# Split weight products ahead of the first attention, weights of the next stage loaded ahead of both barriers, and the values of the first batch ahead of its scores

**Profile.** The page is one execution under the profiler, slowest core; times in us unless marked ns, Lnnn a source line. Parts: engine busy times, 40 slices in busy tenths (PEclk is TensorE's granted clock), DMA queues, the critical chain, the costliest instruction groups (busy, mean ns, idle before and its releaser), DMA issues. The chain is left out here.

```text
span 3544.4 us, 58962 instructions
## 1 busy us (share of the span) xinstructions
PE 3406.2 (96%) x22656; PEld 3074.8 (87%) x22656; DVE 2117.4 (60%) x3559; ACT 1848.5 (52%) x3543; POOL 1009.1 (28%) x916
## 2 busy tenths in 40 slices
PE   6999999999999999999999999989999999999999
PEld 4898898898898899899899889779889898888988
DVE  2587587487488488578578668644443444434442
ACT  2588488488488488578568668722222221222221
POOL 1244245145145244334334424401011120101100
PEclk8999999999999999999999999999999999999999
DMA  6432532532533433433433343221211111212101
GB/s 276 112 98 71 158 90 76 156 94 81 155 87 90 133 97 99 137 87 96 130 97 99 99 128 92 69 86 42 66 60 43 65 49 60 68 40 72 49 24 37
DMA packets 197719, 324.88 MB, mean 92 GB/s; under 512 B 22976, under 2 KB 154176, under 8 KB 195648
## 3 DMA queue, kind: packets, MB, share of 16 engines
q1 hardware_dynamic: 197440, 321.11, 30.8%
HBM read 176.31 MB, written 44.04 MB: 62 GB/s over the span
## 5 line engine op out<-in xcount | busy, mean ns | idle before, releaser
L1067 POOL TENSOR_SCALAR probs<-probs,inverse 128x1024 f32<-128x1024 f32 x512 | 575.4, 1124 | 1124.8 <-DVE inverse L984 1124.2
L988 DVE TENSOR_TENSOR pt_lo<-turn,pt_hi 128x512 fp32r<-128x512 f32 x1024 | 698.8, 684 | 79.6 <-ACT pt_hi L880 56.7
L880 ACT ACTIVATE pt_hi<-turn 128x512 fp32r<-128x512 f32 x1024 | 610.6, 596 | 139.5 <-PE turn L747 112.0
L872 ACT ACTIVATE probs<-slot,neg_max 128x1024 f32<-128x1024 f32 x512 | 569.5, 1112 | 207.5 <-DVE neg_max L978 207.5
L747 PE MATMUL turn<-tables,probs 128*128 128x128 f32 x4096 | 619.1, 274 | 44.5 <-DVE pt_lo L988 38.8
L978 DVE TENSOR_REDUCE neg_max<-slot 128x1 f32<-128x1024 f32 x512 | 618.9, 1210 | 8.8 <-PE slot L731 7.0
L747 PEld LDWEIGHTS turn<-tables,probs 128*128 128x128 f32 x4096 | 484.8, 141 | 131.6 <-POOL probs L1067 44.5
L731 PE MATMUL slot<-k_both,q_both 128*128 128x512 f32 x2048 | 559.3, 395 | 8.2 <-DMA q_both<-pt_hi 7.0
L763 PE MATMUL mix<-pt_hi,vt 128*128 128x256 f32 x2048 | 494.2, 323 | 3.5 <-DVE pt_lo L988 2.4
L763 PE MATMUL mix<-pt_lo,vt 128*128 128x256 f32 x2048 | 410.7, 282 | 0.0
L731 PEld LDWEIGHTS slot<-k_both,q_both 128*128 128x128 f32 x2048 | 352.7, 189 | 58.1 <-DMA q_both<-pt_hi 7.1
(11 more groups left out here) (144 smaller groups left out, 6425.1 us busy)
## 6 DMA issues: line engine op xcount, KB each, us to landing
q_both<-stage SPq DMA_DIRECT2D x496, 128.0 KB, 2.4
x_in<-x SPq DMA_DIRECT2D x120, 512.0 KB, 4.0
w_qk<-w_split_dram SPq DMA_DIRECT2D x64, 512.0 KB, 3.8
w_vo<-w_split_dram SPq DMA_DIRECT2D x64, 512.0 KB, 4.8
k_both<-stage SPq DMA_DIRECT2D x496, 64.0 KB, 2.0
probs<-x SPq DMA_DIRECT2D x32, 512.0 KB, 5.1
x<-probs SPq DMA_DIRECT2D x32, 512.0 KB, 5.5
y<-x SPq DMA_DIRECT2D x32, 512.0 KB, 3.6
```

The source lines that it names most:

```text
L872: nc.scalar.activation(probs[:, k, :], slot[:, r.slot(("S", i, e)), :], ACT.Exp, bias=neg_max[:, k:k + 1], accum_out=total[:, k:k + 1]).th ...
L880: nc.scalar.activation(pt_hi[:, a], turn[:, a % 2], ACT.Copy).then_inc(turn_hi, 1)
L988: nc.vector.tensor_tensor(pt_lo[:, a], turn[:, a % 2], f(pt_hi[:, a]), ALU.subtract).then_inc(turn_lo, 1)
L1067: nc.gpsimd.tensor_scalar(probs[:, k, :], probs[:, k, :], inverse[:, k:k + 1], 1.0, ALU.mult, ALU.mult).then_inc(probs_ready, 1)
```

**Timings so far.**

| what | value |
|---|---|
| time, median of 3 runs | 3546.6 us (3546.59 to 3548.01) |
| the profiled execution: its own time, its span | 3546.28 us, 3544.4 us |
| busy: PE, DVE, ACT, POOL | 96%, 60%, 52%, 28% of the span |
| PE busy in 0 to 10, 10 to 20 us | 0.00, 2.60 us |
| PE busy in 40 to 50, 50 to 60, 70 to 80, 90 to 100 us | 5.49, 8.03, 7.25, 5.80 us |
| granted clock in 90 to 100, 100 to 110, 110 to 120 us | 1.00, 0.66, 1.00 |
| granted clock in 2300 to 2312, 2324.4 to 2330, 2330 to 2340 us | 1.00, 0.54, 1.00 |
| first n_hi of the first norm on ACT, last work of DVE on first_x | starts at 21.37 us, ends at 30.00 us |
| starts of matmuls of 512 columns at the end of the first attention | 0.23 us apart |
| loads of w_v and w_p issued; first product on PE | 4.69 and 5.26 us; 18.55 us |
| first issue of DMA in `attend_heads`, its first matmul | 78.02 us, 81.75 us |
| first issue of DMA in `attend_single`, its first matmul | 2316.40 us, 2324.41 us |

**Task.**

```python
# layer 0: 8 heads of 64 channels
n = group_norm(x, gn_w, gn_b)                       # eps 1e-5
q, k, v = split(einsum('dc,bchw->bdhw', qkv_w, n))  # per head
attn = softmax(q . k / sqrt(512), over all 1024 key positions)
x = einsum('dc,bchw->bdhw', out_w, attn . v) + out_b + x
# layer 1: one head of 512 channels
h = group_norm(x, gn_scale, gn_bias)                # eps 1e-6
q, k, v = conv1x1(h, wq, bq), conv1x1(h, wk, bk), conv1x1(h, wv, bv)
out = softmax(q . k / sqrt(512)) . v
x = x + conv1x1(out, wp, bp)
```

**Change tried.** In `split_weights` the loads of wv and wp come first and those of the layer-0 weights last. The products are split into hi and lo as they leave PSUM and stored in two parts, in halves; a second PSUM tile (w_flip) lets transposes run beside product halves, and DVE shares the copies. SyncE then issues the loads of w_qk and w_v before the block ends. The weight tiles of all stages are three tiles allocated once (w_a, w_b, w_c); k_both's even half is w_c. In `attend_heads` the first batch's value projections 0 and 1 stand ahead of its scores on PE, ACT and DVE, and at the end of the last batch the split products are loaded into the tiles that have come free. `attend_single` splits nothing, and only its SyncE waits for the stores of x1.

```diff
+        PRODUCT_PARTS = {M_V: (1, 3), M_G: (4, 5)}
...
+        def staging(which, half):
+
+            return w_bc[half][:] if which == M_V else w_a[:, 2 * half:2 * half + 2]
 
...
-            load(0)
+            def store_product(n, which, half, done):
+                sp.wait_ge(prod_lo, n + 1)
+                sp.dma_start(pairs_dram[:, which, 2 * half:2 * half + 2], f(staging(which, half))).then_inc(done, 16)
+
+            def load_qk(which, chunk):
+                sp.dma_start(f(w_bc[0][:, which]), scratch[:, chunk]).then_inc(qk_loaded[which], 16)
+
+            sp.dma_start(wv[:], w_in[:, W_V1:W_V1 + KT, :]).then_inc(pair_in, 16)
+            sp.dma_start(wp[:], w_in[:, W_P1:W_P1 + KT, :]).then_inc(pair_in, 16)
             for i in range(KT):
                 sp.dma_start(first_x[:, i], x[0, i * P:(i + 1) * P, :]).then_inc(x_loaded[i], 16)
             sp.dma_start(vecs[:], v_in).then_inc(small_in, 16)
             sp.dma_start(tables[:], t_in).then_inc(small_in, 16)
-            load(1)
-            sp.dma_start(wv[:], w_in[:, W_V1:W_V1 + KT, :]).then_inc(pair_in, 16)
-            sp.dma_start(wp[:], w_in[:, W_P1:W_P1 + KT, :]).then_inc(pair_in, 16)
             sp.dma_start(wq[:], w_in[:, W_Q1:W_Q1 + KT, :]).then_inc(qk_in, 16)
             sp.dma_start(wk[:], w_in[:, W_K1:W_K1 + KT, :]).then_inc(qk_in, 16)
+            load(0)
+            load(1)
+            store_product(0, M_V, 0, m_stored)
+            store_product(1, M_V, 1, m_stored)
             for g in range(GROUPS_OF_4):
                 store(g)
                 if g + 2 < GROUPS_OF_4:
                     load(g + 2)
-            for n, which in enumerate((M_V, M_G)):
-                sp.wait_ge(prod_copied, n + 1)
-                sp.dma_start(pairs_dram[:, which], pairs[:, which]).then_inc(prod_stored, 16)
+            sp.wait_ge(m_stored, 32)
+            sp.wait_ge(stored[0], 16)
+            load_qk(0, W_QK + 1)
+            load_qk(1, W_QK)
+            store_product(2, M_G, 0, g_stored)
+            store_product(3, M_G, 1, g_stored)
             for k in range(2):
                 sp.wait_ge(stored[k], 16 * (GROUPS_OF_4 // 2))
-            sp.wait_ge(prod_stored, 32)
+            sp.wait_ge(g_stored, 32)
+            for c in range(4):
+                sp.dma_start(f(w_a[:, c]), scratch[:, W_V + c]).then_inc(v_loaded[c], 16)
...
-            hi(0)
-            hi(1)
+            def product_hi(which, half):
+                act.wait_ge(prod_done, PRODUCT_PARTS[which][half])
+                nc.scalar.activation(staging(which, half)[:, :, 0], prod[:, 2 * half:2 * half + 2, :], ACT.Copy
+                                     ).then_inc(prod_hi, 1)
+
+            def q_rows(half):
+                act.wait_ge(flipped, half + 1)
+                nc.scalar.activation(wq_rows[:, 2 * half:2 * half + 2], (flip[:], prod[:, 0:2])[half], ACT.Copy
+                                     ).then_inc(q_rows_copied, 1)
+
+            product_hi(M_V, 0)
             for ct in range(KT):
                 norm.tile_hi(act, 0, ct, first_x[:, ct], n_hi[:, ct])
-            for g in range(2, GROUPS_OF_4):
+            product_hi(M_V, 1)
+            q_rows(0)
+            q_rows(1)
+            for g in range(GROUPS_OF_4):
                 hi(g)
-            act.wait_ge(prod_done, 1)
-            nc.scalar.activation(pairs[:, M_V], prod[:, :, :], ACT.Copy).then_inc(prod_copied, 1)
-            for n, rows in enumerate((wq_rows, wk_rows)):
-                act.wait_ge(rows_full, n + 1)
-                nc.scalar.activation(rows[:], prod[:, :, :], ACT.Copy).then_inc(rows_copied, 1)
-            act.wait_ge(prod_done, 2)
-            nc.scalar.activation(pairs[:, M_G], prod[:, :, :], ACT.Copy).then_inc(prod_copied, 1)
+            product_hi(M_G, 0)
+            product_hi(M_G, 1)
...
+            def product_lo(n, which, half):
+                dve.wait_ge(prod_hi, n + 1)
+                if which == M_G:
+                    dve.wait_ge(m_stored, 32)
+                nc.vector.tensor_tensor(staging(which, half)[:, :, 1], prod[:, 2 * half:2 * half + 2, :],
+                                        f(staging(which, half)[:, :, 0]), ALU.subtract).then_inc(prod_lo, 1)
+
+            def k_rows(half):
+                dve.wait_ge(flipped, half + 3)
+                nc.vector.tensor_copy(wk_rows[:, 2 * half:2 * half + 2], (flip[:], prod[:, 2:4])[half]
+                                      ).then_inc(k_rows_copied, 1)
+
             for ct in range(KT):
                 dve.wait_ge(x_loaded[ct], 16)
                 norm.tile_stats(dve, 0, ct, first_x[:, ct])
             dve.wait_ge(group_full, 1)
-            norm.after_means(dve, 0, group[:, 0, 0:KT], group_read, 1)
+            norm.after_means(dve, 0, group[:, 0], group_read, 1)
             dve.wait_ge(group_full, 2)
-            norm.after_vars(0, group[:, 1, 0:KT], group_read)
-            lo(1)
+            norm.after_vars(0, group[:, 1], group_read)
+            product_lo(0, M_V, 0)
             norm.coefficients(dve, 0, 0)
             for ct in range(KT):
                 norm.tile_mid(dve, 0, ct, first_x[:, ct])
-            for g in range(2, GROUPS_OF_4):
+            product_lo(1, M_V, 1)
+            k_rows(0)
+            k_rows(1)
+            for g in range(GROUPS_OF_4):
                 lo(g)
             nc.vector.tensor_tensor(pair_bias[:], vecs[:, V_BQ, :], vecs[:, V_BK, :], ALU.mult).then_inc(bias_multiplied, 1)
...
         @block.tensor
         def _(pe):
-            pe.wait_ge(small_in, 32)
-            norm.mean_matmul(pe, 0, group[:, 0, 0:KT]).then_inc(group_full, 1)
-            norm.var_matmul(pe, 0, group[:, 1, 0:KT]).then_inc(group_full, 1)
-            pe.wait_ge(pair_in, 32)
-
-            for ct in range(KT):
-                for mt in range(KT):
-                    last = nc.tensor.matmul(prod[:, ct, :], wv[:, mt, ct * P:(ct + 1) * P], wp[:, mt, :],
-                                            start=(mt == 0), stop=(mt == KT - 1))
-            last.then_inc(prod_done, 1)
+            def product(cts, w, v):
+                for ct in cts:
+                    for mt in range(KT):
+                        last = nc.tensor.matmul(prod[:, ct, :], w[:, mt, ct * P:(ct + 1) * P], v[:, mt, :],
+                                                start=(mt == 0), stop=(mt == KT - 1))
+                last.then_inc(prod_done, 1)
+
+            def flips(w, half, out):
+                for m in range(2):
+                    for kt in range(KT):
+                        mt = 2 * half + m
+                        last = nc.tensor.transpose(out[:, m, kt * P:(kt + 1) * P], w[:, kt, mt * P:(mt + 1) * P],
+                                                   tables[:, 0:P])
+                last.then_inc(flipped, 1)
 
...
 
+            pe.wait_ge(pair_in, 32)
+            product((0, 1), wv, wp)
+            pe.wait_ge(small_in, 32)
+            norm.mean_matmul(pe, 0, group[:, 0]).then_inc(group_full, 1)
+            product((2,), wv, wp)
+            norm.var_matmul(pe, 0, group[:, 1]).then_inc(group_full, 1)
+            product((3,), wv, wp)
+            pe.wait_ge(qk_in, 32)
+            flips(wq, 0, flip)
+            pe.wait_ge(prod_lo, 1)
+            flips(wq, 1, prod[:, 0:2])
+            pe.wait_ge(q_rows_copied, 1)
+            flips(wk, 0, flip)
+            pe.wait_ge(prod_lo, 2)
+            flips(wk, 1, prod[:, 2:4])
             bias_columns(0, wp, V_BV)
-            pe.wait_ge(qk_in, 32)
-            for n, w in enumerate((wq, wk)):
-                if n == 0:
-                    pe.wait_ge(prod_copied, 1)
-                else:
-                    pe.wait_ge(rows_copied, n)
-                for mt in range(KT):
-                    for kt in range(KT):
-                        last = nc.tensor.transpose(prod[:, mt, kt * P:(kt + 1) * P], w[:, kt, mt * P:(mt + 1) * P],
-                                                   tables[:, 0:P])
-                last.then_inc(rows_full, 1)
-            pe.wait_ge(rows_copied, 2)
-
-            for ct in range(KT):
-                for mt in range(KT):
-                    last = nc.tensor.matmul(prod[:, ct, :], wq_rows[:, mt, ct * P:(ct + 1) * P], wk_rows[:, mt, :],
-                                            start=(mt == 0), stop=(mt == KT - 1))
-            last.then_inc(prod_done, 1)
+            pe.wait_ge(q_rows_copied, 2)
+            pe.wait_ge(k_rows_copied, 2)
+            product((0, 1), wq_rows, wk_rows)
+            product((2, 3), wq_rows, wk_rows)
...
-        w_qk = sb("w_qk", [P, 2, 2, KT, P], F32R)
-        w_vo = sb("w_vo", [P, 4, 2, HALF], F32R)
+        probs = sb("probs", [P, KEPT, N])
+        w_qk = w_bc[0].rearrange("p s a (k m) -> p s a k m", k=KT)
         vt = sb("vt", [P, JT, HEADS, P], F32R)
         q_both = sb("q_both", [P, 2, 2, N], F32R)
-        k_both = sb("k_both", [P, 2, 2, N], F32R)
+        k_both = (w_bc[1].rearrange("p e a n -> p e (a n)"), sb("k_both1", [P, 2, N], F32R))
```

(141 more changed lines are left out.)

**Effect.** New time over old: 0.9941, so faster.

The changed kernel takes 3526.14 us (median of 4 runs, 3521.49 to 3530.49) against 3546.6 us before: a ratio of 0.9941, 95% interval 0.9924 to 0.9958, some 20.5 us less. On a second chip the two medians were 3525.70 and 3548.57 us, a ratio of 0.9934 (0.9920 to 0.9949).

The account below looks back on a forecast made before the run. PE was taken to bind both attentions, so only its idle time counts: minus 5.5 us (first barrier), 6 (first scores) and 12 (second barrier) sum to minus 23.5 us, 3523 us, with 3514 to 3533 us holding it 8 times in 10.

Parts of the forecast that it names:

- the second barrier: Before the last stage: PE's 12.45 us idle shrinks to about 2.5 us, minus 10 us, plus some 2 us of clock: minus 12.
- the first scores: Before the first attention's first scores: two value projections fill some 5.5 us of PE's 6.97 us wait; minus 6 us with clock.
- the first barrier: Before the first attention: PE starts near 76 us instead of 81.75, with 13.6 MB moved at 433 GB/s; minus 5.5 us, least certain.
- Only idle stretches of PE change: Whole kernel: the change acts only where PE stands idle, at three places; nothing in the steady batches changes.
- An earlier first matmul is worth as much time: First attention: PE's start near 76 us instead of 81.75 was entered in the sum as minus 5.5 us.
- Values ahead of scores give 6 us: First batch: two value projections fill some 5.5 us of PE's wait for q_both, and the clock falls for less long.
- The strongest way to the other side: Split stage gets longer, first attention starts 20 us late, clock gives nothing back: about 3552 us; slower by over 0.2%: 0.02.

**Why the prediction was right, with two terms off.**

The main cause of the 20.5 us is idle time of PE taken away at two places, with the clock that idle time costs. At the second barrier PE waited 12.45 us before and 2.35 us after; with the stores of x1 awaited ahead of that barrier and the product loads issued behind it again, the kernel took 11.9 us more. Ahead of the first scores PE waited 6.97 us before and 1.78 us after; with the scores put back ahead of the value projections, it took 7.0 us more. On that chip the whole change was worth 22.9 us (3548.57 to 3525.70), so 4.1 us are left for the first barrier and the rest; this last part is a remainder and was not measured alone, and the runs of the kernel before spread over 9.1 us there.

That the time came within some 3 us of the forecast is in part luck: the first barrier was forecast 3.0 us too high and the first scores at least 1.3 us too low, and the two errors stand against each other.

Step by step:

- *Only idle stretches of PE change.* Right. PE's busy time stayed at 3406 to 3407 us. In the profiled executions 2.5 us came at the first barrier, 8.1 up to the first transpose and 10.1 at the second barrier. The batches had been forecast not to move, and they did not: in the first profiled execution 1.4 and 3.1 us of the lead were lost in them, but a second one of the same kernel needed 2156.9 us from the first to the last transpose of the first attention and 1163.4 us from the first transpose of the last stage to its end, as the kernel before did (2156.9 and 1163.4).
- *The first barrier gives 5.5 us, since the bytes behind the first scratch store move at 433 GB/s.* Over-forecast; it gave 2.5 us, and 1.3 us in the second profiled execution of the changed kernel. The first store was placed well (forecast about 40 us, issued at 38.16 us), and so was the mechanism, DMA and then four loads on SyncE. The mis-sized term is the rate: 433 GB/s was one ten-microsecond row of the old kernel, and from 40 to 77 us the DMA moved 354 GB/s at a busy share of 0.94. It was not standing idle: from 66 to 70 us it was busy for 95% of the time and moved 229 GB/s. Why the rate fell there is not shown. The stretch that was forecast at 31 us (13.6 MB at that rate) took 38.8 us, from 38.16 to 76.95 us, where the last product store had landed. That is 7.8 us too long, and two other errors hid part of it: the start came 1.8 us early, and from the landing to PE's first matmul there were 2.3 us (1.74 of them for the four issues) where the forecast had left 5. So PE started at 79.29 us, not near 76. With SyncE's wait and its four loads moved behind the barrier PE started at 71.46 us, which shows what held it. The Trainium skill, page "DMA: Bandwidth & Descriptors", section Specifications, gives a fabric ceiling of 435 GB/s; the 433 GB/s row of this case agrees, as it lies just under it, so that a rate near the ceiling had been used as a mean.
- *An earlier first matmul is worth as much time.* This step was implied, and it does not hold in general. With the wait and the loads behind it moved, the first matmul came 9.0 us earlier and the kernel took 0.8 us less: by its trace the keys have to be copied by DMAs that the same SyncE issues, and these had to wait for the same stores.
- *Values ahead of scores give 6 us.* Right in mechanism, too small: 7.3 us from the first matmul to the first transpose when this alone was undone (48.4 against 41.2 us). Against the kernel before, this stretch is 8.1 and 7.6 us shorter in the two profiled executions. The filled idle time was sized well (5.2 us, forecast 5.5); the mis-sized term is the clock, forecast at 0.5 us and worth some 2 us: behind the old wait of 6.97 us the granted clock was 0.55 from 100 to 107 us and the eight score matmuls took 3.75 us, after the change it was 1.00 and they took 2.06 us.
- *The second barrier gives 12 us, 10 of waiting and 2 of clock.* Right: 10.1 us less idle time, and another 1.5 us by the last stage's first score (from 19.2 to 20.7 us ahead), 2.9 us in the second profiled execution. What had filled the old wait was mostly the wait for the stores of x1 and the loads: with those put back and nothing split, PE waited 11.86 us. That is 0.6 us less than before, with twice the bytes to load in place of the splits, so it is not the price of the splits alone, which the old trace names as the last releaser of PE (DVE w_g); by that trace they held PE for at most some 2.2 us.
- *The strongest way to the other side, a first stage that ends 20 us late.* It did not come; the first stage ended earlier. The DMA had little to do at first, as this rival said (159 GB/s from 30 to 40 us), but the forecast had counted that in; what it missed was the rate afterwards.

The sum of the three terms was 23.5 us; measured in the same places it is 2.5 + 8.1 + 11.6 = 22.2 us. In the second profiled execution of the changed kernel the same places give 1.3 + 7.6 + 13.0 = 21.9 us, and the kernel ended 21.9 us ahead. In the first it ended 17.6 us ahead, some 4.5 us short of its own 22.2. Of these, 3.0 us go with the clock: from the first transpose of the last stage on it had 61.4 us at the lower clock, where the kernel before and the second execution both had 54.6. The other 1.4 us, in the batches of the first attention, have no cause shown here, but the second execution does not have them, so they are no effect of the change.

The Trainium skill, page "TensorE: Matmul & The Clock Gate", section "HAM oscillation — how this bites in real kernels", says that a wait for a DMA can throttle the PE, and that the penalty is the throttled time times one half. The traces agree within what they resolve: behind the wait of 6.97 us for a DMA the granted clock was 0.55, and over the last stage 10.1 us more at 1.2 GHz went with 4.6 us more time.

**What to carry to other kernels.**

A barrier between stages is best read by what PE waits for, one link after the other: the wait named by the profile (here the last split on DVE) may be worth a microsecond or two while the wait for stores and the loads ahead of it are worth ten. Price a stage that is bound by DMA with the mean rate of a long busy stretch, not with its best row, and count the issues that a queue makes ahead of a barrier. Moving a wait from one side of a barrier to the other won nothing here (0.8 us, within the spread), as the first DMAs that the next stage needed came from the queue that held the wait.

**What the runs showed of the hardware.**

- Issues of DMAs stand in the way of a barrier: by the trace four of them held the first one for 1.74 us, and PE's first matmul followed 0.6 us after the last.
- The busy share of the DMA does not tell its rate: 423 GB/s from 50 to 60 us at a share of 0.99, 229 GB/s from 66 to 70 us at 0.95.
- The time of one program follows its mean granted clock, some 3 us for each 0.001: eight runs of the kernel before went from 3543.38 us at 0.986 to 3552.47 us at 0.983. In the last stage the clock drops again and again (13 times in one execution of the changed kernel, 15 in the other), and how much time at the lower level falls into one execution (58.0 or 68.1 us, same kernel) changes from run to run. Changes worth less than about 5 us are better read from the same matmul in two traces than from two medians.
- The lower clock outlasts the wait ahead of it: behind 6.97 us of waiting the granted clock was 0.55 from 100 to 107 us, and 5.2 us of that idle time filled were worth 7.3 us.
